# A two-layer graph attention network: the first layer's layer norms leave the attention's row loop and stand beside the second layer's first products, which go tile by tile over three weight blocks

**Profile.** How to read it: one execution, slowest core, us unless ns; L and a number is a source line. 1 busy time by engine, 2 the same in 40 slices (tenths; PEclk the granted TensorE clock), 3 DMA queues, 4 the chain that set the end, 5 groups by cost and what they waited for, 6 DMA issues and landing times.

```text
span 1286.3 us, 21106 instructions
## 1 busy us (share of the span) xinstructions
PE 1113.9 (87%) x8043; PEld 928.0 (72%) x8043; DVE 1031.8 (80%) x1739; ACT 651.3 (51%) x1080; POOL 162.4 (13%) x155
## 2 busy tenths in 40 slices
PE   3878747888889887557999999999979999999996
PEld 1334435666666665347999999999969888888885
DVE  7987479999999999988763349999989675358874
ACT  0323588999999997432231026666651322223332
POOL 2000000000000000211431001111150105330111
PEclk9999968999999999688999999999999999999998
DMA  3000220202012020372023541020304103435221
GB/s 130 1 26 37 74 73 37 80 1 81 32 50 81 1 86 13 121 217 80 2 83 119 213 138 48 28 74 1 132 17 165 45 26 111 154 124 188 73 72 46
DMA packets 39859, 98.95 MB, mean 77 GB/s; under 512 B 4467, under 2 KB 17147, under 8 KB 39765
## 3 DMA queue, kind: packets, MB, share of 16 engines
q1 hardware_dynamic: 39766, 97.66, 22.4%
HBM read 70.74 MB, written 26.90 MB: 76 GB/s over the span
## 4 chain that ended last, share of the span: by engine, by line
PE 40%; DVE 38%; issue 13%; ACT 4%; DVEq 2%; DMA 1%; POOL 1%; SPq 0%; POOLq 0%; ACTq 0%
PE psum L879 13%; DVE R L1485 13%; PE psum L961 12%; PE psum L989 8%; DVE R L1473 6%; DVE R L1631 5%; DVE R L1621 4%; PE psum L777 2%; DVE LC L1348 2%; DVE et_lo L1648 1%; PE psum L942 1%; DVE LC L1349 1%; PE psum L677 1%; ACT LC L1095 1%; DVE stats L1493 1%
## 5 line engine op out<-in xcount | busy, mean ns | idle before, releaser
L818 PE MATMUL psum<-ident,R 128*128 128x128 f32 (+3 forms) x1200 | 161.2, 283 | 71.5 <-ACT R L1110 71.1
L818 PEld LDWEIGHTS psum<-ident,R 128*128 128x128 f32 (+3 forms) x1200 | 130.8, 144 | 114.0 <-ACT R L1110 98.7
L1485 DVE CUSTOM_DVE_ANT_0 R<-R,LC 128x1250 f32<-128x1250 f32 x120 | 176.0, 1467 | 0.0
L1110 ACT ACTIVATE R<-R,row_max 128x1250 f32<-128x1250 f32 x120 | 161.1, 1343 | 29.3 <-DVE row_max L1485 27.4
L879 PE MATMUL psum<-w_hi,x1T_hi 128*128 128x256 f32 (+1 forms) x480 | 137.8, 287 | 20.1 <-issue 13.2
L832 PE MATMUL psum<-R 128*64 128x256 f32 (+3 forms) x1200 | 150.1, 390 | 0.3 <-ACT R L1120 0.3
L1120 ACT COPY R<-psum 128x1280 f32<-128x1280 f32 x120 | 143.0, 1192 | 0.6 <-PE psum L818 0.6
L879 PE MATMUL psum<-w_lo,x1T_hi 128*128 128x256 f32 (+1 forms) x480 | 136.8, 285 | 0.0
L879 PE MATMUL psum<-w_hi,x1T_lo 128*128 128x256 f32 (+1 forms) x480 | 136.7, 285 | 0.0
L1918 POOL TENSOR_TENSOR rstd<-rstd,minus_half 128x1 f32<-128x1 f32 (+1 forms) x40 | 38.6, 964 | 743.9 <-DVE rstd L1498 743.9
L1473 DVE SCALAR_TENSOR_TENSOR R<-R 128x1250 f32<-128x1250 f32 x80 | 122.3, 1529 | 1.3 <-DMA R<-rows_spill 1.3
(11 more groups left out here) (219 smaller groups left out, 2649.8 us busy)
## 6 DMA issues: line engine op xcount, KB each, us to landing
R<-rows_spill SPq DMA_DIRECT2D x20, 625.0 KB, 5.3
rowbuf<-rows_spill SPq DMA_DIRECT2D x14, 625.0 KB, 5.3
lc_spill<-LC SPq DMA_DIRECT2D x9, 625.0 KB
LC<-lc_spill SPq DMA_DIRECT2D x9, 625.0 KB, 5.9
res_spill<-colbuf SPq DMA_DIRECT2D x36, 128.0 KB, 1.9
R<-res_spill SPq DMA_DIRECT2D x9, 512.0 KB, 3.6
R<-in_x_dram SPq DMA_DIRECT2D x1, 3456.0 KB
res_spill<-R SPq DMA_DIRECT2D x9, 384.0 KB
```

The lines of the kernel that those rows point to most:

```text
L818: last = e.transpose(turn0[r % 2][0:m, s, 0:n_dst], ring[0:n_dst, r % RING0, s * P:s * P + m], ident[0:n_dst, 0:n_dst])
L1110: e.activation(ring[0:m, r % RING0, :], ring[0:m, r % RING0, :], ACT.Exp, bias=row_max[0:m, r % RING:r % RING + 1], scale=-1.0, accum_out= ...
L1485: e.tensor_tensor_reduce(slot, slot, LC[0:m, i, :], 1.0, MIN_CEILING, ALU.add, ALU.min, row_max[0:m, r % RING:r % RING + 1]).then_inc(S.le ...
```

**Old kernel.**

| What | Value |
|---|---|
| Time, median of 3 runs | 1289.01 us (1285.94 to 1290.69) |
| Profiled execution: its own time, its span | 1287.97 us, 1286.3 us |
| Busy: PE, DVE, ACT | 87%, 80%, 51% |
| Mean granted clock of TensorE | 0.955 |
| Row loop, 300 to 360 us: PE, DVE, ACT busy | 53.03, 60.00, 56.03 us of 60 |
| 800 to 840 us: PE, DVE busy | 40.00, 39.69 us of 40 |
| Granted clock, 540 to 560, 580 to 600, 600 to 620 us | 0.76, 0.82, 0.95 |
| Waits of PE before a product: at 575 us, at 593 us | 10.5, 6.8 us |
| Loads of the Wr1 blocks, 768 KB, issue to landing | 4.6 us |
| Split of a tile, `x1T_lo`, on DVE | 0.95 us |

**Computes.**

```python
x = _layernorm(x + _L0_gnn_ref(x, src, dst, ...))         # 12 heads of 64, residual, relu
# _L1_gnn_ref, x is 1250 x 768:
h = gat_conv(x, edge_index, W1, a_src1, a_dst1, b1, 4, 256, True)   # xl = x @ W1 (768 x 1024), dots with a_src, a_dst
h = relu(layer_norm(h, g1, be1))
h = h + (x @ Wr1 + br1)                                   # Wr1 is 768 x 1024
# then a second gat_conv and norms, 1 head of 768
```

**Patch.** The sums and norms of all ten tiles now stand after the row loop. The first 30 products go tile by tile over blocks 2, 0 and 1, each tile's norm one or two tiles ahead of its products. The dots of these 30 come after the last norm. Five buffers for the residual loads replace seven slots; two of them are filled only after the last use of the attention's products. GpSimd makes the `lo` half of block 1, and block 2 is loaded and split inside the row loop. Buffers of weight blocks and biases move, and the start of the next attention (`leaky1(0)`, the turn of the row vectors) comes some products later.

```diff
-        early, late = range(0, 6), range(6, NT)
-        order1 = [(b, i) for tiles in (early, late) for b in range(WBUFS1) for i in tiles]
+        order1 = [(b, i) for i in range(NT - 2) for b in (2, 0, 1)]
+        order1 += [(0, NT - 2), (1, NT - 2), (0, NT - 1), (1, NT - 1), (2, NT - 2), (2, NT - 1)]
...
+        turn_after1 = {(2, i): i + 1 for i in range(NT - 2)}
+        turn_after1[(0, NT - 2)] = NT - 1
+        POOL1 = 1
+        split_order1 = [2, 0, 1] + list(range(WBUFS1, BLOCKS1))
+        split_after1 = {28: 3, 31: 4, 35: 5, 48: 6, 55: 7}
+        rest_after1 = {9: 3, 19: 4, 45: 5, 48: 6, 55: 7}
...
+            for t in range(X0 - X0_LATE):
                 load_x0(t)
             e.wait_ge(S.leaky0, ROWS0)
+            load_w1(2)
             e.wait_ge(S.turned0, ROWS0)
             load_w1(0)
+            load_w1(1)
+            for t in range(X0 - X0_LATE, X0 + 4):
+                load_x0(t)
...
             for r in range(ROWS0):
                 n, j = divmod(r, 4)
                 if r + 2 < ROWS0:
                     leaky0(r + 2)
                 if r + 1 < ROWS0:
                     least0(r + 1)
-                if n - 2 >= first:
-                    u = n - 2 - first
-                    if j in (1, 2):
-                        first_sum(2 * u + j - 1)
-                    if j == 3:
-                        for i in unit_tiles(u):
-                            first_norm(i)
...
+            first_sum(0)
+            first_sum(1)
+            first_norm(0)
+            rest_w1(2)
+            rest_w1(0)
+            rest_x1(0)
+            first_norm(1)
+            for i in range(2, NT):
                 first_sum(i)
+                rest_x1(i - 1)
                 first_norm(i)
+            rest_x1(NT - 1)
+            for p in range(NT * WBUFS1):
+                dots1(p)
+                if p in rest_after1:
+                    rest_w1(rest_after1[p])
...
-            for p, step in enumerate(order1):
-                if p < XLS1:
-                    dots1(p)
-                else:
-                    add_br1(p)
+            for p in range(XLS1, BLOCKS1 * NT):
+                step = order1[p]
+                add_br1(p)
+                if p in rest_after1:
+                    rest_w1(rest_after1[p])
+                if p < XLS1 + NT:
+                    dots1(p - NT)
```

More of the change, by code:

```diff
@@ L199, in gnn_kernel @@
             "p (s d) -> p s d", s=NT) for b in range(2)]
[L200 to L206, removed]
+        X0 = 5
+        X0_LATE = 2
+        x0 = [view(rows_flat, b * D, [D]) for b in range(X0 - X0_LATE)]
+        x0 += [view(R2, (NT - 2) * HC + b * D, [D]) for b in range(X0_LATE)]
+        assert (X0 - X0_LATE) * D <= 2 * N and NT * D <= (NT - 2) * HC and X0_LATE * D <= 2 * HC
         BLOCKS1, WBUFS1 = 2 * H1, 3
-        w1_words = 2 * KT * C1
-        w1_raw = [view(R1, b * w1_words + KT * C1, [KT, C1]) for b in range(WBUFS1)]
+        w1_words = KT * C1
+        w1_at = [(0, w1_words), (2 * w1_words, RING0 * N + 2 * w1_words), (RING0 * N, RING0 * N + w1_words)]
+        w1_raw = [view(R1, lo, [KT, C1]) for hi, lo in w1_at]
+        br1_at = [3 * w1_words, RING0 * N + 3 * w1_words]
         b1_b = view(rows_flat, 0, [HC])
@@ L215, in gnn_kernel @@
         a1_b = [view(colbuf, b * 2 * C1, [2, C1]) for b in range(3)]
-        br1_b = [view(colbuf, b * C1, [C1]) for b in range(2)]
+        br1_b = [view(R1, at, [C1]) for at in br1_at]
         RES1 = 4
@@ L219, in gnn_kernel @@
         rowsT1 = view(rows_flat, 0, [2, N], F32, H1)
-        assert WBUFS1 * w1_words + D <= RING * N and (2 + RES1) * C1 <= colbuf.shape[1]
+        assert br1_at[0] + C1 <= RING0 * N and br1_at[1] + C1 <= RING * N and (2 + RES1) * C1 <= colbuf.shape[1]
         RING1 = 4
@@ L229, in gnn_kernel @@
         vecs1 = view(R3, 0, [2, HC])
-        assert res1_at[1] + HC <= RING1 * N and RING1 * N + N >= 2 * w1_words
+        assert res1_at[1] + HC <= RING1 * N
         w2_words = 2 * D
@@ L267, in gnn_kernel @@
         with ExitStack() as layer1:
-            w1_tiles = overlay(layer1, *[(f"w1_{part}_{b}", "R1", (2 * b + p) * KT * C1, [KT, C1])
-                                         for b in range(WBUFS1) for p, part in enumerate(("hi", "lo"))],
+            w1_places = sorted((at, f"w1_{part}_{b}") for b in range(WBUFS1)
+                               for at, part in zip(w1_at[b], ("hi", "lo")))
+            w1_tiles = overlay(layer1, *[(name, "R1", at, [KT, C1]) for at, name in w1_places],
                                ("x1T_hi", "R3", 0, [NT * KT, P]), ("x1T_lo", "R3", NT * D, [NT * KT, P]))
-        w1_hi, w1_lo, x1T_hi, x1T_lo = w1_tiles[0:6:2], w1_tiles[1:6:2], w1_tiles[6], w1_tiles[7]
+        w1_made = {name: tile for (at, name), tile in zip(w1_places, w1_tiles)}
+        w1_hi, w1_lo = ([w1_made[f"w1_{part}_{b}"] for b in range(WBUFS1)] for part in ("hi", "lo"))
+        x1T_hi, x1T_lo = w1_tiles[2 * WBUFS1:]
         with ExitStack() as attention1:
@@ L307, in gnn_kernel @@
         S.edges_in, S.w_in, S.x_in = (sem(n) for n in ("edges_in", "w_in", "x_in"))
-        S.x0_in = [sem(f"x0_in_{b}") for b in range(X0 + 1)] + [sem("x0_in_late")]
+        S.x0_in = [sem(f"x0_in_{b}") for b in range(X0)]
         S.w1_in = [sem(f"w1_in_{b}") for b in range(WBUFS1)]
@@ L322, in gnn_kernel @@
         S.y_out = [sem(f"y_out_{b}") for b in range(4)]
-        S.const, S.prep, S.edges_turned, S.ends_turned = (sem(n) for n in (
-            "const", "prep", "edges_turned", "ends_turned"))
+        S.const, S.prep, S.edges_turned = (sem(n) for n in ("const", "prep", "edges_turned"))
         CONST_COUNTS, CONST_RHS = 11, 12
@@ L344, in gnn_kernel @@
         S.diag_ln, S.diag_neg, S.lc1 = (sem(n) for n in ("diag_ln", "diag_neg", "lc1"))
-        S.x1_turned, S.x1T_hi, S.x1T_lo, S.w1_hi, S.w1_lo, S.gemm1, S.xl1, S.dots1, S.xl1_b1, S.res1 = (
-            sem(n) for n in ("x1_turned", "x1T_hi", "x1T_lo", "w1_hi", "w1_lo", "gemm1", "xl1", "dots1", "xl1_b1",
+        S.x1_turned, S.x1T_hi, S.x1T_lo, S.w1_hi, S.w1_lo, S.w1_lo_pool, S.gemm1, S.xl1, S.dots1, S.xl1_b1, S.res1 = (
+            sem(n) for n in ("x1_turned", "x1T_hi", "x1T_lo", "w1_hi", "w1_lo", "w1_lo_pool", "gemm1", "xl1", "dots1", "xl1_b1",
                              "res1"))
@@ L389, in gnn_kernel @@
         assert len(at1) == BLOCKS1 * NT and all(b < H1 for b, i in order1[:XLS1])
[L390 to L395, removed]
+        turn_after1 = {(2, i): i + 1 for i in range(NT - 2)}
+        turn_after1[(0, NT - 2)] = NT - 1
+        POOL1 = 1
+        split_order1 = [2, 0, 1] + list(range(WBUFS1, BLOCKS1))
+        rest_order1 = [b for b in split_order1 if b != POOL1]
+        split_after1 = {28: 3, 31: 4, 35: 5, 48: 6, 55: 7}
+        rest_after1 = {9: 3, 19: 4, 45: 5, 48: 6, 55: 7}
         def block_done1(b):
@@ L400, in x0_loaded, with w1_loaded @@
         def x0_loaded(t):
-            if x0_slot[t] > X0:
-                return S.x0_in[X0 + 1], 3 * 16
-            return S.x0_in[x0_slot[t]], 16 * (x0_use[t] + 1)
+            return S.x0_in[t % X0], 16 * (t // X0 + 1)
+        def w1_loaded(b):
+            return S.w1_in[b % WBUFS1], 16 * (b // WBUFS1 + 1)
         def emptied1(p):
@@ L421, in slot1 @@
         def slot1(r):
-            return ring1[:, (r + 1) % RING1, :]
+            return ring1[:, r % RING1, :]
         def cols_of(tiles):
@@ L453, in load_x0 @@
                 i, part = divmod(t, 2)
-                b = x0_slot[t]
-                if x0_use[t]:
-                    past, past_part = divmod(max(v for v in range(t) if x0_slot[v] == b), 2)
+                if X0 - X0_LATE <= t < X0:
+                    e.wait_ge(S.used0, UNITS0)
+                if t >= X0:
+                    past, past_part = divmod(t - X0, 2)
                     e.wait_ge(S.x0_added if past_part else S.res_added, past + 1)
-                e.dma_start(x0[b][0:rows[i], :],
-                            (x if part else res_dram)[row_slice(i), :]).then_inc(S.x0_in[min(b, X0 + 1)], 16)
+                e.dma_start(x0[t % X0][0:rows[i], :],
+                            (x if part else res_dram)[row_slice(i), :]).then_inc(S.x0_in[t % X0], 16)
             def store_x1(i):
@@ L478, in load_br1 @@
             def load_br1(q):
-                if q < 2:
-                    e.wait_ge(S.dots1, 2 * XLS1)
-                else:
+                if q >= 2:
                     e.wait_ge(S.res1, block_done1(H1 + q - 2) - XLS1)
@@ L519, in sync_program @@
             load_a1(0)
[L520 to L523, removed]
+            for t in range(X0 - X0_LATE):
                 load_x0(t)
             e.wait_ge(S.leaky0, ROWS0)
-            load_x0(X0_LATE)
+            load_w1(2)
             e.wait_ge(S.turned0, ROWS0)
             load_w1(0)
[L529 to L532, removed]
             load_w1(1)
[L534 to L539, removed]
-                store_x1(i)
+            for t in range(X0 - X0_LATE, X0 + 4):
+                load_x0(t)
```

(88 more changed lines are left out.)

**Effect.** Run time went down by 1.1%.

The changed kernel takes 1273.57 us (median of 4 runs, 1273.04 to 1275.66), beside 1288.22 us for the kernel before in the same comparison: a ratio of 0.9889, 95% interval 0.9866 to 0.9911. The profiled execution took 1274.06 us, its span is 1272.3 us, its mean granted clock 0.962.

A forecast was written before the change was run, and what follows sets the result against it. VectorE bounds the row loop, then TensorE the products. The loop loses 27 us; the first product starts near 549 instead of 575; products take 192 us again, ending near 742 instead of 767: 25 us off 1289, predicted 1265 us, between 1256 and 1277.

The forecast's parts named there:

- the row loop of the first attention: Last head pair, VectorE-bound: without five sums and four normalisations, 27 us, the loop should end near 526 instead of 553.4 us.
- The norms hide beside the products: Norm stage: three products and a turn on TensorE, about 7.1 us a tile, cover VectorE's 6.5 us.
- The way to a slower kernel that it named: Norm stage's thin work keeps TensorE's clock low, near 13 us a tile: 59 us more, 1323 us; chance of slower 0.05.
- From the loop to the first product: Last products, residual loads, one tile's norm, turn and split: 22 to 24 us, first product near 549 instead of 575 us.
- the price of the deferred dots: After the norms, VectorE must do 30 deferred pairs of dots before the fifth residual product, 1.25 us a pair.
- the wait before weight block 3: Among the products: 2 us at block 3, whose load can start only three products ahead.
- the wait before the fifth residual product: Among the products: 4 us, since VectorE must first do 30 deferred pairs of dots and the diagonal.
- a lower clock behind them: TensorE behind the waits at block 3 and the fifth residual product: 2 us of lower clock.
- The products and turns without waits: On TensorE: the 80 products and ten turns need about 179 us, at 2.1 us a product.
- The low clock at the start: Start of the products on TensorE: some 5 us of low clock.

**Why the prediction was right in its direction and cause, and its gain too large.**

**What made the kernel faster.** The kernel went from 1288.2 to 1273.6 us, 14.7 us less; the prediction was 1265, 24 us less than the 1289.0 that it set out from. The main cause is the row loop of the first attention, which VectorE bounds. Five sums of 4.86 us and four normalisations of 0.67 us stood ahead of the last row's minimum; the prediction put 27 us on their going. The loop went from 366.2 to 339.1 us, 27.1 us less. With the norms of six tiles put back into the loop, and the new order of the products kept, the loop took 366.2 us again and the kernel 1291.5 us, against 1273.6 for the change and 1289.1 for the kernel before beside it. In that run the first product came 15.7 us later than in the change, not 27.1: with the first tiles' norms made inside the loop, 13.8 us lie between its end and the first product, and 24.9 in the change. So under the new order the shorter loop is worth some 16 us at the first product and 17.9 in the kernel's time; under the old order it was not run.

**The norms hide beside the products.** The prediction held that three products and a turn on TensorE, about 7.1 us a tile, cover 6.5 us of VectorE. They do: from 554.85 to 625.5 us TensorE has no wait, and VectorE is idle 0.6 us a tile. The way to a slower kernel that it named, a clock that stays low through the norm stage, did not come: the granted clock was 0.66 from 553 to 560 us and 1.00 from there to 620.

**From the loop to the first product.** Predicted were 22 to 24 us, measured were 24.9, and 21.9 before. VectorE stood 8.65 us for the second residual load, and the first tile's normalisation stands behind the second tile's sum. That normalisation took 2.39 us instead of 0.67, beside the subtraction for block 1 that the change gave to GpSimd.

**The step that failed** is the price of the deferred dots. The prediction counted 1.25 us a pair, from a mean that mixes dots made alone with dots made beside GpSimd, and gave 2 us to the wait before weight block 3, 4 us to the wait before the fifth residual product and 2 us to a lower clock behind them. A deferred pair took 1.57 us, because GpSimd adds a bias to the previous product at the same time, and the low half of block 3 stood behind ten such pairs. The waits were 7.6 and 7.9 us, 9.5 us more than the two that were forecast, and 30 pairs at 0.32 us more make 9.6. Behind each the granted clock was lower (0.86 from 633 to 645 us, 0.80 from 672 to 685), and TensorE made 88 matmuls in either stretch, where at full clock the 12 and 13 us would hold some 103 and 112 (172 in 20 us): by this estimate some 4.5 us were lost, not 2. So the products took 197.2 us instead of 192.

That this is no more than 5 us over is luck: two other terms were too large. The products and turns without waits were put at 179 us, where the prediction's own 2.1 us a product and 0.8 us a turn make 176. The low clock at the start was put at 5 us; the first product took 3.4 us instead of 2.1, and the granted clock was 1.00 from 560 us on. With what was measured the sum is 176 + 1.3 + 7.6 + 7.9 + 4.5 = 197 us.

That the dots are the cause of both waits is shown from three sides. With those dots cut to 8 columns the kernel took 1257.9 us, 15.6 less than the change, and the waits fell to 2.5 us in all. With the low half of block 3 made four pairs sooner, its wait fell to 1.6 us, but the later one grew to 11.9, and the kernel took 1277.2 us, no faster. With GpSimd's additions held back, a dot took 425 ns in the mean instead of 679, VectorE came to the residual products 16 us sooner, and the two waits shrank to 2.9 us together; the kernel still took 1271.4 us, because the 40 additions then ran without a gap and VectorE's subtraction for the last weight block, which met them, took 18.71 us instead of 1.75, so that TensorE stopped for 10.1 us further on.

The Trainium skill, "SBUF — State Buffer", section "Who interferes with whom", says that a VectorE instruction with two inputs in SBUF contends with a GpSimd instruction that reads SBUF, that the shared ports are an exclusive lock, and that the order of issue decides which of the two is blocked. The trace of the change agrees in both directions: a dot took 0.95 us beside an addition already running and 0.42 us alone, and an addition took 2.18 us beside a subtraction of VectorE already running, and 0.72 us otherwise. The run with the additions held back differs: there VectorE's subtraction took 18.71 us, while some 25 additions that began after it went ahead, so beside a stream without gaps the order of issue alone did not decide.

**The sum, by the two traces.** Loop -27.1; loop to first product +3.0; products +5.6 (191.6 to 197.2); behind the products +0.8 (519.4 to 520.2); ahead of the loop +3.6. That is -14.1, and the spans differ by 14.0. The prediction had some 25. The 3.6 us ahead of the loop lie in code that the change hardly touches: the same work ran at a granted clock of 0.85 to 0.91 from 90 to 150 us, against 0.91 to 1.00 before. In the profiles of the four kernels that were made from the changed one, in none of which the work ahead of the loop was edited, the loop began between 187.4 and 190.6 us, and at 187.4 (187.2 before the change) where the granted clock over that stretch was the 0.97 of the kernel before. So the changed code can come to the loop as early; whether the change makes the lower clock likelier, one profile of each kernel cannot tell.

**What to carry to other kernels.**

Work moved out of a loop that an engine fills shortens the loop by its full busy time, here 27.1 us. It is worth that much only less what must now be done ahead of the next stage's first step: here the first product came 15.7 us sooner than with the norms in the loop. The rest hides if the stage that takes it over is bound by another engine and the margin is counted a tile at a time. But work that is deferred to make that margin is a debt: add up what stands in the engine's order ahead of the next thing that another engine needs, at the duration it has beside its new neighbours, and not at a mean over all places. And a hole that follows from such a debt isn't mended by moving one item forward; the next hole grows by as much.

**What the runs showed of the hardware.**

A pair of dots over 8 columns, made beside GpSimd's additions, took 1.06 us, as much as an undisturbed pair of whole dots (1.05 us). With the dots cut, the first of a pair went from 0.95 to 0.70 us, since it waits for GpSimd's addition (0.73 us) either way, and the second from 0.42 to 0.17.

GpSimd's additions cost VectorE most where they follow each other without a gap: a subtraction that takes 1.75 us by itself took 18.71 us beside 40 additions in one piece, and ended 1.6 us behind the last. VectorE's additions out of a bank, with one input in SBUF, took 0.42 us beside the same stream, as they did without it.

A wait put down to "issue" can be a wait on VectorE: the 7.6 us before block 3 ended 0.1 us after VectorE's subtraction for that block, and fell to 1.6 us when that subtraction was made sooner.
